# Four layers with low-rank adapters on one core: first loads issued in turns, an early silu table, rank loads spread out, a quarter of a product moved ahead

**Profiler page.** The page is one execution under the profiler, slowest core; times in us unless marked ns, Lnnn a source line. Parts: engine busy times, 40 slices in busy tenths (PEclk is TensorE's granted clock), DMA queues, the critical chain, the costliest instruction groups (busy, mean ns, idle before and its releaser), DMA issues.

```text
span 289.9 us, 4880 instructions
## 1 busy us (share of the span) xinstructions
PE 281.8 (97%) x1544; PEld 231.7 (80%) x1544; DVE 175.5 (61%) x294; ACT 132.7 (46%) x236; POOL 50.9 (18%) x65
## 2 busy tenths in 40 slices
PE   8899999999999999999999999999999999999993
PEld 3698888887788888888888888888788888888882
DVE  5899999869985643345543363957185563341244
ACT  3789878337665343234343244542144434322232
POOL 1200000079993000000000000000599000000000
PEclk9999999999999999999999999999999999999999
DMA  7964232224315344333234431122756424500003
GB/s 202 402 246 146 64 109 73 76 58 150 112 45 198 100 142 143 114 115 139 89 127 147 132 109 51 40 102 75 197 166 217 144 82 142 181 0 2 1 2 145
DMA packets 21164, 34.69 MB, mean 120 GB/s; under 512 B 2900, under 2 KB 10964, under 8 KB 21140
## 3 DMA queue, kind: packets, MB, share of 16 engines
q1 hardware_dynamic: 20852, 34.04, 35.7%
q10 hardware_dynamic: 288, 0.35, 0.4%
HBM read 32.29 MB, written 2.10 MB: 119 GB/s over the span
## 4 chain that ended last, share of the span: by engine, by line
PE 81%; SPq 6%; DMA 4%; ACT 3%; DVE 2%; issue 2%; DVEq 0%; ACTq 0%
PE ps L368 23%; PE ps L369 23%; PE ps L370 23%; PE ps L514 3%; PE ps L397 3%; DMA y<-x_dram 3%; DMA wd<-wd_dram 2%; PE ps L541 2%; PE ps L575 1%; SPq L260 1%; SPq L292 1%; SPq L294 1%; SPq L306 1%; DVE bl L1139 1%; ACT y_hi L696 1%
## 5 line engine op out<-in xcount | busy, mean ns | idle before, releaser
L368 PE MATMUL ps<-y_hi,wgu_hi 128*128 128x512 f32 x176 | 69.0, 392 | 1.0 <-ACT silu_g L852 1.0
L369 PE MATMUL ps<-y_lo,wgu_hi 128*128 128x512 f32 x176 | 68.8, 391 | 0.0
L370 PE MATMUL ps<-y_hi,wgu_lo 128*128 128x512 f32 x176 | 68.5, 389 | 0.0
L368 PEld LDWEIGHTS ps<-y_hi,wgu_hi 128*128 128x128 f32 x176 | 33.0, 188 | 7.8 <-issue 1.6
L370 PEld LDWEIGHTS ps<-y_hi,wgu_lo 128*128 128x128 f32 x176 | 33.0, 188 | 7.1
L369 PEld LDWEIGHTS ps<-y_lo,wgu_hi 128*128 128x128 f32 x176 | 33.1, 188 | 6.0
L368 PE MATMUL ps<-act_hi,wd_hi 128*128 128x512 f32 x88 | 34.7, 394 | 0.0
L369 PE MATMUL ps<-act_lo,wd_hi 128*128 128x512 f32 x88 | 34.5, 392 | 0.0
L370 PE MATMUL ps<-act_hi,wd_lo 128*128 128x512 f32 x88 | 34.3, 389 | 0.0
L940 DVE TENSOR_TENSOR wgu_lo<-wgu,wgu_hi 128x1024 fp32r<-128x1024 f32 x22 | 28.9, 1314 | 5.3 <-ACT wgu_hi L696 5.3
L852 ACT ACTIVATE silu_g<-ps 128x512 f32<-128x512 f32 x22 | 13.1, 596 | 39.6 <-PE ps L514 39.6
(11 more groups left out here) (170 smaller groups left out, 484.1 us busy)
## 6 DMA issues: line engine op xcount, KB each, us to landing
wgu<-wgu_dram SPq DMA_DIRECT2D x22, 512.0 KB, 3.3
blr<-bgu_dram SPq DMA_DIRECT2D x88, 64.0 KB
wd<-wd_dram SPq DMA_DIRECT2D x22, 256.0 KB, 3.7
y<-x_dram SPq DMA_DIRECT2D x4, 512.0 KB, 7.4
out_dram<-y SPq DMA_DIRECT2D x7, 256.0 KB, 3.1
w<-w_dram SPq DMA_DIRECT2D x2, 512.0 KB, 7.5
w_room<-w_dram SPq DMA_DIRECT2D x2, 512.0 KB, 10.0
bdr<-bd_dram SPq DMA_DIRECT2D x8, 128.0 KB
```

Source lines behind the costliest of these rows:

```text
L368: nc.tensor.matmul(out, w_hi, r_hi, start=start, stop=False, skip_group_check=True)
L369: nc.tensor.matmul(out, w_hi, r_lo, start=False, stop=False, skip_group_check=True)
L370: return nc.tensor.matmul(out, w_lo, r_hi, start=False, stop=stop, skip_group_check=True)
```

**Old kernel.**

| | before |
|---|---|
| time, median of 3 (lowest to highest) | 290.78 us (290.31 to 290.86) |
| the profiled execution: own time / span | 291.73 / 289.9 us |
| busy: PE, DVE, ACT, POOL | 97%, 61%, 46%, 18% of the span |
| granted TensorE clock, mean | 0.998 of full speed |
| DVE busy from 18.3 to 68 us | 45.97 of 49.7 us |
| table load of ScalarE ahead of the first silu | 1.28 us, from 77.94 us |
| ScalarE's idle time ahead of the y_hi casts at 75.04 us | 2.30 us |
| a stage of the third layer (a wgu slot to the next) | about 8.7 us |
| the 32 products through b3 at the end (L575) | 3.84 us |

**Computes.**

```python
x = x + x @ W.T + 2 * lora(top-2 experts of x)            # router over 8 experts, rank 16
x = x + x @ w_eff.T       # w_eff: codebook-quantised (weight + lora_delta), group 128, plus lora_delta
gate = x @ W_gate.T + 0.5 * lora_gate[adapter of the sequence](x)   # F = 1376, rank 16
up   = x @ W_up.T   + 0.5 * lora_up[adapter](x)
act  = silu(gate) * up
x = x + act @ W_down.T + 0.5 * lora_down[adapter](act)
x = x + ((x @ B3[adapter3].T) @ A3[adapter3].T) * 1.0     # rank 16
```

**Modification.** Four edits. (1) SyncE waits until the first half of w1 has landed before it issues the second half of x, and until the first half of x has landed before it issues W0. (2) ScalarE runs a silu of one column into a new tile `warm` behind the first cast of tg. (3) The rank loads bd and a3 of the second half, eight loads issued in one go behind block 2 of the second half, are issued in four pairs, behind blocks 9 and 10 of the first half and blocks 1 and 2 of the second. (4) The four products of the first quarter of y through b3 stand ahead of `down_lora(1)` instead of behind it.

```diff
--- before.py
+++ after.py
@@ -103,6 +103,7 @@
         b0_lo = sb("b0_lo", [P, D], F32R)
         scale = sb("scale", [P, KC * KC])
         rscale = sb("rscale", [P, KC * KC])
+        warm = sb("warm", [P, 1])
         low = sb("low", [P, KC * KC])
         cbt = sb("cbt", [P, 6, NCB])
 
@@ -245,7 +246,9 @@
             for c in (0, 2):
                 sp.dma_start(aw[:, c:c + 2], t["aw"].rearrange("p (c n) -> p c n", c=KC)[:, c:c + 2]).then_inc(ld_aw, 16)
             load_x(0)
+            sp.wait_ge(ld_w1[0], 16)
             load_x(1)
+            sp.wait_ge(ld_x[0], 32)
             for c in range(0, KC, 2):
                 sp.dma_start(w0[:, c:c + 2], w0v[:, c:c + 2]).then_inc(ld_w0[c // 2], 16)
             load_w1(1)
@@ -281,18 +284,13 @@
                 i3 = adapter3(b)
                 sp.dma_start(b3r[:, b], t["b3"][bass.ds(i3, 1)].rearrange("a p n -> (a p) n")).then_inc(ld_b3, 16)
 
-            def load_bd_a3(h):
-
-                if h == 1:
-                    sp.wait_ge(p_bd, 2)
-                    sp.wait_ge(p_a3, 2)
-                for b in range(HB):
-                    i2 = adapter2(HB * h + b)
-                    i3 = adapter3(HB * h + b)
-                    sp.dma_start(grouped(bdr[:, b // 2], b % 2),
-                                 repeated(t["bd"][bass.ds(i2, 1)].rearrange("a r n -> (a r) n"))).then_inc(ld_bd, 16)
-                    sp.dma_start(grouped(a3r[:, b // 2], b % 2),
-                                 repeated(t["a3"][bass.ds(i3, 1)].rearrange("a r n -> (a r) n"))).then_inc(ld_a3, 16)
+            def load_bd_a3(h, b):
+                i2 = adapter2(HB * h + b)
+                i3 = adapter3(HB * h + b)
+                sp.dma_start(grouped(bdr[:, b // 2], b % 2),
+                             repeated(t["bd"][bass.ds(i2, 1)].rearrange("a r n -> (a r) n"))).then_inc(ld_bd, 16)
+                sp.dma_start(grouped(a3r[:, b // 2], b % 2),
+                             repeated(t["a3"][bass.ds(i3, 1)].rearrange("a r n -> (a r) n"))).then_inc(ld_a3, 16)
 
             def load_wgu(j, q, s, h):
 
@@ -320,7 +318,8 @@
             load_wd(0, 0, 0)
             for b in range(NB):
                 load_ad(b)
-            load_bd_a3(0)
+            for b in range(HB):
+                load_bd_a3(0, b)
             for b in range(NB):
                 load_b3(b)
             for h in range(2):
@@ -335,8 +334,8 @@
                     if h == 0 and j == 1:
                         load_wgu(2, (n0 + 2) // 2, n0 % 2, h)
                     load_wgu(j + 2, (n + 2) // 2, n % 2, h)
-                if h == 1:
-                    load_bd_a3(1)
+                    if h == 1:
+                        load_bd_a3(1, j + 1)
 
                 with sp.Fori(0, 3) as i:
                     for k in range(2):
@@ -350,6 +349,9 @@
                     load_wd(j, n // 2, n % 2)
                     if h == 0:
                         load_wgu(j - 9, (n + 2) // 2, n % 2, 1)
+                        sp.wait_ge(p_bd, 2)
+                        sp.wait_ge(p_a3, 2)
+                        load_bd_a3(1, j - 9)
 
             ov = t["out"].rearrange("(c p) n -> p c n", p=P)
             for h in range(2):
@@ -595,10 +597,8 @@
                     nc.tensor.matmul(ps[:, banks[o]], ident_r[:], hi, start=start, stop=False, skip_group_check=True)
                     nc.tensor.matmul(ps[:, banks[o]], ident_r[:], lo, start=False, stop=False, skip_group_check=True)
 
-                pe.wait_ge(p_b3, 2)
-                pe.wait_ge(v_out, KC)
-                for c in range(KC):
-                    b3_product(1, c, y_hi[:, c, half(1)], y_lo[:, c, half(1)], c == 0, False)
+                for c in range(1, KC):
+                    b3_product(1, c, y_hi[:, c, half(1)], y_lo[:, c, half(1)], False, False)
                 for c in range(KC):
                     pe.wait_ge(a_dn, c + 1)
                     pe.wait_ge(v_dn, c + 1)
@@ -686,6 +686,9 @@
                             t_select(3, 0, GATE)
                         last = down_part(*at(NJ - 1), o)
                     last.then_inc(s_d, 1)
+            pe.wait_ge(p_b3, 2)
+            pe.wait_ge(v_out, KC)
+            b3_product(1, 0, y_hi[:, 0, half(1)], y_lo[:, 0, half(1)], True, False)
             down_lora(1)
             last_results()
 
@@ -866,6 +869,7 @@
             cast(ident_r[:], ident).then_inc(a_ident, 1)
             split_wgu(0, 1)
             stacked_gate(0, TDOWN)
+            nc.scalar.activation(warm[:], consts[:, 0:1], ACT.Silu)
             result_split(1)
             for h in range(2):
                 n0 = NJ * h
```

**Outcome.** The kernel needs nearly the same time, 0.28% less.

The kernel takes 289.94 us (median of 22 runs, 289.04 to 292.13) beside 290.73 us of the kernel before (22 runs, 289.37 to 291.64): ratio 0.9972, 95% interval 0.9959 to 0.9986, so 0.8 us less. The prediction was 288.8 us. The profiled execution has 290.62 us and a span of 288.8 us, 1.1 us less than before.

A forecast was written before the change was run, and what follows sets the result against it. TensorE, busy for 97% of the span, was taken as the bound. Savings of 0.8 + 0.5 + 0.5 + 0.24 = 2.0 us were to bring 290.8 to 288.8 us, range 287.8 to 290.2.

The forecast's parts named there:

- the loads in turns: At the start, the first half of x lands earlier, taking most of TensorE's 1.2 us wait before the router: 0.8 us.
- the early silu table: Table load of 1.28 us moved into ScalarE's 2.3 us pause, removing TensorE's wait behind the first silu: 0.5 us.
- Spreading the rank loads: Eight rank loads over four stages no longer hold up the wd load that feeds the second silu wait: 0.5 us.
- moving a quarter of the products through b3: Near 277 us, four products taking 0.48 us fill TensorE's 0.24 us wait for td: 0.24 us saved.
- TensorE is the bound, and only its waits can be won: Whole kernel: TensorE is busy for 97% of the span, so time can only come out of its few waits.
- W0 may land 2.9 us later and cost more than all the gain: At the start, W0's delay puts VectorE 2.6 us past its slack; kernel ends at 292.1 us; chance of slower 0.06.

**Why the prediction was wrong.**

The kernel became 0.8 us faster (ratio 0.9972, 0.9959 to 0.9986), where 2.0 us were forecast. Two of the four terms of the forecast failed in their mechanism: the loads in turns (0.8 us forecast, 0.04 us measured) and the early silu table (0.5 us forecast; the stretch that holds it, from TensorE's first adapter ranks to the down ranks of the first half, became 0.18 us longer). The other two were right in theirs and too small. Spreading the rank loads took 0.79 us out of TensorE's walk through the third layer, and moving a quarter of the products through b3 took 0.36 us out of the end; in every kernel that has these edits the two stretches agree to 0.02 us. With the rank loads alone put back into one burst, the walk took 94.65 us again instead of 93.78 (94.57 before), and the ratio was 0.9994 instead of 0.9972, though these two intervals overlap.

- *TensorE is the bound, and only its waits can be won.* It held: in the profiled execution the way from the first router product to the last products became 1.0 us shorter, all of it at TensorE's waits.
- *Issuing the first loads in turns lets the first half of x land early enough for 0.8 us.* This is the step that failed first. The router started at 10.86 us instead of 10.90. The step took for granted, with no row for it, that the second half of x and W0, issued behind the first half, delay it. With the second half held back until the first had landed, in a single run, the loads moved only 34 GB/s from 9.0 to 10.8 us, where the kernel before moved 411, and the router still started at 10.97 us. So x was not slowed by what is issued behind it on the same queue. The trace agrees with the Trainium skill, "DMA: Bandwidth & Descriptors", section "Queues, rings and completion order": each DMA engine consumes the descriptors of a ring in order. What x waited for was its own last part: from 9.8 to 10.5 us the DMA engines were 7% busy, about one engine of 16 by our estimate, and the last raise of x's semaphore came 1.07 us after the one before it. Why that part comes late stays open.
- *W0 may land 2.9 us later and cost more than all the gain.* It did not happen: W0 was issued at 10.74 us instead of 5.00, and VectorE waited 0.57 us for it, as before (0.58). What the turns did delay was not in the forecast: the two small loads of the adapter indices stand behind W0, SyncE can't issue an adapter load without them, and GpSimd began on the ranks at 61.98 us instead of 59.87.
- *The early table saves the 0.5 us wait for the first silu.* This step failed too. The wait did go, which saved 0.52 us, but 3 us later a wait for `act_a`, the gated product that VectorE writes, cost 0.70 us: from the start of the products ahead of the wait to the second product behind it, 1.35 us passed instead of 1.87 at the silu, and 1.17 us instead of 0.47 at `act_a`. VectorE wrote `act_a` 1.46 us late. GpSimd, now shifted, had just begun a product of two tiles when two of VectorE's subtractions started, and these took 2.20 us instead of 1.23 (`wgu_lo`, for a gate and up weight) and 1.77 us instead of 0.81 (`wd_lo`, for a down weight). In the kernel before, `wgu_lo` began 0.21 us ahead of GpSimd's product instead of 0.16 us behind one, and it was the product that took long, 2.16 us instead of 1.29. The trace agrees with the Trainium skill, "SBUF — State Buffer", section "Who interferes with whom": a VectorE instruction with two inputs in SBUF contends with a GpSimd instruction that reads SBUF. `wd_lo` is such a one; the copies of y out of PSUM kept their 2.48 us for four. With the turns taken out, GpSimd started at 60.28 us, the wait for `act_a` was gone and the stretch that holds the table was 0.73 us shorter than in the change; with the turns in and only the indices loaded early, it was gone too. It is no fixed price, though: another kernel with the turns and the early table, alike up to that point, did not wait, and without the early table, with the turns in, `wd_lo` took 1.77 us as well but `wgu_lo` 1.23, and `act_a` was in time. What the forecast left out is the next event in line: it removed the wait for silu without asking when VectorE would deliver what TensorE needs after it.
- *Spreading the rank loads saves 0.5 us.* The mechanism was right and the size too small: 0.79 us. The wait in the trace was 0.51 us, but the matmul behind a wait starts its successor late as well: from the last product before the wait to the second after it 1.20 us passed, where two steps take 0.46 us. That is 0.74 us.
- *The quarter through b3 saves 0.24 us.* Right, with 0.36 us measured: 0.24 us of wait, and eight products behind the wait took 1.03 us and take 0.96 us without it. The rest, 0.05 us, lies in steps around it that are a little closer.

So in the profiled pair: 0.04 for x, -0.18 for the stretch with the table, 0.79 and 0.36, together 1.0 us of the 1.1 us between the spans.

What stays open: in how many executions the wait for `act_a` appears, and so what the turns and the early table are worth on the average. The ratios do not order themselves by the traces: 0.9961 without the turns, 0.9952 without the early table, 0.9972 with both, 0.9996 with neither, with intervals of about 0.002 to 0.003 to either side. The intervals without the early table (0.9933 to 0.9972) and with neither (0.9974 to 1.0017) just miss each other, as if the turns were worth 1.3 us by themselves; but the profiled spans of these two kernels are both 288.6 us, and the router started later with the turns (11.08 us beside 10.68). The kernel with neither has a span 1.3 us shorter than the kernel before, and a time 0.1 us shorter by its ratio, which no run here explains. The router's start alone varied from 9.95 to 11.16 us with no relation to the edits; in all eight executions it came 0.13 to 0.14 us after the last part of x.

**What to carry to other kernels.**

Before holding loads back to let another land first, see whether the later ones take anything from it: on one queue they may not, as here, where x waited for its own last part. And what is held back has followers of its own (here two loads of a few bytes, on which every adapter load hung). When a wait is removed, ask for each next need of the same engine whether its deliverer is ready, at the engine's new time; a wait of 0.5 us moved 3 us on is worth nothing. A wait costs more than its length in the trace, here 0.74 us for 0.51, so loads in a burst that delay one needed load are well spread over stages with slack.

**What the runs showed of the hardware.**

- A load can hang on one late part while almost all else is done: the DMA engines were 7% busy from 9.8 to 10.5 us, with 26 to 27 GB/s, and x was seen only at 10.86 us. With the second half of x queued behind it, the router started at 10.90 us, no later than without it (10.97 us).
- VectorE's subtraction of two SBUF tiles and GpSimd's product of two tiles stretched each other, and in the pairs listed here the one that began first kept its time. Subtraction begun 0.16 us behind the product: 2.20 us instead of 1.23. Begun 0.10 us behind: 1.77 us instead of 0.81. Begun 0.21 us ahead: 1.23 us, and the product 2.16 us instead of 1.29.
- So a shift of GpSimd doesn't come out in proportion. Counted from the first product of the adapter ranks (`t_up`), GpSimd began 1.5, 2.0 and 2.2 us later in three kernels with the turns than in the kernel before, and `act_a` came 0.1, 0.5 and 1.5 us later.
- The first matmul after a wait takes 0.30 to 0.34 us to its successor's start, where the step is 0.23 us. A step of 0.34 us also stands behind the 32 short adapter products, without a listed wait (79.39 to 79.73 us in the change).
